# Four of eight key blocks as rounded pairs instead of two, with a new step table and the running sum of the output by accumulating DMA

### Which function is being tuned?

```python
theta = einsum('bhwc,cd->bhwd', x, w_theta).reshape(B, 4096, 32)
phi   = maxpool2x2(einsum('bhwc,cd->bhwd', x, w_phi)).reshape(B, 1024, 32)
attn  = softmax(einsum('bnd,bmd->bnm', theta, phi), axis=-1)
g     = maxpool2x2(einsum('bhwc,cd->bhwd', x, w_g)).reshape(B, 1024, 128)
y     = sigma * (attn @ g) @ w_out + x            # 16 x 4096 x 256

m = mean(y over all pixels);  f = y - m           # f: 256 x 65536
ff = (1 - EPS) * f @ f.T / (n - 1) + EPS * eye(256)
out = inverse(cholesky(ff)) @ f * gamma + beta
```

### Which lines change?

- `is_split` now takes the odd steps: four of eight key blocks. GpSimd still rounds all of them (`e_hi`). The rests (`e_lo`) of the steps 1 and 5 of a tile are computed by VectorE in the step before (`rest_e`), those of 3 and 7 by GpSimd.
- The sum of y for the mean (`y_sum`) is taken by a DMA that accumulates, issued by GpSimd, and not by a GpSimd addition.
- A table (`XHI_STEPS`, `PHI_STEPS`) says in which steps the next image's x is rounded and phi is stacked. ScalarE writes one copy of phi in place of three small copies; a DMA makes the second. sigma is multiplied into w_out once at setup, and the scaling of each tile by it on VectorE falls away.
- Within a step VectorE takes the maximum first, y is rounded at block 7 in place of 5, the rest of g is split off four steps after its rounding, and the last moments of an image move from step 57 to 61.

```diff
@@ stream constants
-    MOMENT_STEPS = (13, 29, 45, 57)
+    MOMENT_STEPS = (13, 29, 45, 61)
+    XHI_STEPS = (4, 10, 14, 20, 26, 30, 34, 42)
+    PHI_STEPS = (6, 12, 16, 22, 24, 34, 36, 40)
@@ setup, vector
+                dve.tensor_scalar(w_o[:, :], w_o[:, :], sig[:, 0:1], None, ALU.mult).then_inc(s_wscaled, 1)
@@ which steps are split
         def is_split(q):
-            return q % 4 == 3
+            return q % 2 == 1
+        def on_vector(q):
+            return q % 4 == 1
@@ sync
+                    def second_phi(k):
+                        buf, place = which(k)
+                        cols = slice(place * P, (place + 1) * P)
+                        sp.wait_ge(s_phihi, k + 1)
+                        sp.dma_start(phi[DA:2 * DA, buf, cols].bitcast(F32),
+                                     phi[0:DA, buf, cols].bitcast(F32)).then_inc(s_phi2[buf], 16)
@@ tensor, attend(q)
-                            pe.wait_ge(s_elo, splits(q + 1))
+                            if on_vector(q):
+                                pe.wait_ge(s_elov, rests(q + 1, True))
+                            else:
+                                pe.wait_ge(s_elo, rests(q + 1, False))
@@ scalar
-                    def stack_phi(k):
+                    def phi_hi(k):
                         act.wait_ge(s_phipool, k + 1)
-                        if k >= 2:
-                            act.wait_ge(s_philo, k - 1)
-                        act.copy(phi_hi[SHIFT:, k % 2, :], phi_pool[SHIFT:, k % 2, :]).then_inc(s_phihi, 1)
-                        act.wait_ge(s_phihi, k + 1)
-                        for m in range(2):
-                            act.copy(phi[m * DA:(m + 1) * DA, buf, cols],
-                                     phi_hi[SHIFT:, k % 2, :].bitcast(F32)).then_inc(s_phi, 1)
+                        act.copy(phi[0:DA, buf, cols], phi_pool[:, k % 2, :]).then_inc(s_phihi, 1)
@@ vector
+                    def rest_e(q):
+                        slot = splits(q) % SPLIT_RING
+                        dve.wait_ge(s_ehi, splits(q + 1))
+                        used = split_before(q, SPLIT_RING)
+                        if used is not None:
+                            dve.wait_ge(s_av, used + 1)
+                        dve.tensor_tensor(e_lo[:, slot, :], e_val[:, q % RING, :], e_hi[:, slot, :].bitcast(F32),
+                                          ALU.subtract).then_inc(s_elov, 1)
@@ vector, weight_scale(t)
-                        dve.wait_ge(s_recip, t + 1)
-                        dve.tensor_scalar(scale[:, t % 2, :], recip[:, t % 2, :], sig[:, 0:1], None,
-                                          ALU.mult).then_inc(s_scale, 1)
@@ vector, the loop over steps
                         t, b = divmod(q, MB)
+                        _n, kind, k = at_step.get(q - 1, (None, None, None))
+                        if kind == "chunk":
+                            maximum(k)
                         if b in (3, 5) and t >= 1:
                             residual(t - 1, b // 5)
-                        if b == 5 and t >= 1:
+                        if b == 7 and t >= 1:
                             split_y(t - 1)
                         if b == 2:
                             weight_scale(t)
                         if b == 0 and t >= 1:
                             split_o(t - 1)
...
+                        if q + 1 < last_q and is_split(q + 1) and on_vector(q + 1):
+                            rest_e(q + 1)
@@ gpsimd
+                        if on_vector(q):
+                            return
                         pool.wait_ge(s_ehi, splits(q + 1))
@@ gpsimd, sum_y(t)
-                        pool.tensor_tensor(y_sum[:, :, :], y_sum[:, :, :], y_val[:, t % 3, :, :],
-                                           ALU.add).then_inc(s_ysum, 1)
+                            pool.wait_ge(s_ysum, 16 * t)
+                        pool.dma_start(y_sum[:, :, :], y_val[:, t % 3, :, :], accum_op=ALU.add).then_inc(s_ysum, 16)
```

More of the change, by code:

```diff
@@ L107, in attention_whitening_kernel @@
         phi = sb("phi", [P, 2, M], F32R)
-        phi_pool = sb("phi_pool", [P, 2, P])
-        phi_hi = sb("phi_hi", [P, 2, P], F32R)
+        phi_pool = sb("phi_pool", [DA, 2, P])
         g_pool = sb("g_pool", [P, MB, P])
@@ L115, in attention_whitening_kernel @@
         total = sb("total", [P, TURNS, NC])
-        scale = sb("scale", [P, 2, NC])
         recip = sb("recip", [P, 2, NC])
@@ L133, in attention_whitening_kernel @@
         s_const0 = sem("s_const0")
+        s_ysum = sem("s_ysum")
+        s_wscaled = sem("s_wscaled")
         s_const = sem("s_const")
@@ L161, in attention_whitening_kernel @@
         s_phihi = isem("s_phihi")
-        s_phi = isem("s_phi")
+        s_phi2 = [isem("s_phi2_0"), isem("s_phi2_1")]
         s_philo = isem("s_philo")
@@ L171, in attention_whitening_kernel @@
         s_elo = isem("s_elo")
+        s_elov = isem("s_elov")
         s_av = isem("s_av")
@@ L176, in attention_whitening_kernel @@
         s_recip = isem("s_recip")
-        s_scale = isem("s_scale")
         s_y = isem("s_y")
@@ L180, in attention_whitening_kernel @@
         s_ylo = isem("s_ylo")
-        s_ysum = isem("s_ysum")
         s_mom = isem("s_mom")
@@ L227, in _ @@
                 dve.wait_ge(s_setup_dma, 16 * SETUP_LOADS)
+                dve.tensor_scalar(w_o[:, :], w_o[:, :], sig[:, 0:1], None, ALU.mult).then_inc(s_wscaled, 1)
+                dve.wait_ge(s_wscaled, 1)
                 tp = [(w_t[:, :, :], slice(k * DA, (k + 1) * DA)) for k in range(3)]
@@ L255, in is_split, with rests @@
         def is_split(q):
-            return q % 4 == 3
+            return q % 2 == 1
+        def on_vector(q):
+            return q % 4 == 1
         def splits(q):
             return sum(is_split(k) for k in range(q))
+        def rests(q, vector):
+            return sum(is_split(k) and on_vector(k) == vector for k in range(q))
         def split_before(q, n):
@@ L314, in stream, with projected @@
             rows = tiles if closing else tiles + 2
+            project_at = {step: k for step, kind, k in items if kind == "project"}
+            def projected(q, steps, later=0):
+                image, step = divmod(q - later, STEPS)
+                if step not in steps:
+                    return None
+                return project_at.get(image * STEPS + PROJ_STEPS[steps.index(step)])
             def half_of(kind, k):
@@ L362, in _ @@
                             load_xt(k)
+                        for k in range(TILES):
+                            second_phi(k)
+                        sp.wait_ge(s_phi2[0], 16 * TILES)
                         for t in range(2):
@@ L371, in _ @@
                         t, b = divmod(q, MB)
-                        _n, kind, k = at_step.get(q - 4, (None, None, None))
-                        if kind == "project" and k + 4 < loads:
+                        k = projected(q, XHI_STEPS, 2)
+                        if k is not None and k + 4 < loads:
                             load_xt(k + 4)
+                        k = projected(q, PHI_STEPS, 1)
+                        if k is not None:
+                            second_phi(k)
                         if b == 5 and t >= 1:
@@ L390, in _ @@
                         sp.wait_ge(s_row[k], 16 * NC * len(range(2 + k, rows, 2)))
+                        sp.wait_ge(s_phi2[k], 16 * TILES * len(range(2 - k, GROUP, 2)))
                 @block.tensor
@@ L446, in scores @@
                             done = TILES * (1 if opening else image)
-                            pe.wait_ge(s_phi, 2 * done)
+                            pe.wait_ge(s_phi2[image % 2], 16 * TILES * (1 if opening else (image + 1) // 2))
                             pe.wait_ge(s_philo, done)
@@ L609, in _ @@
                             if k >= 2:
-                                stack_phi(k - 2)
-                        stack_phi(TILES - 1)
+                                phi_hi(k - 2)
+                        phi_hi(TILES - 1)
                         copy_g(0)
@@ L623, in _ @@
                             exponentiate(q + AHEAD)
[L625 to L636, removed]
+                        _n, kind, k = at_step.get(q - 1, (None, None, None))
+                        if kind == "chunk":
+                            exp_sum(k)
+                        elif kind == "turn_g":
+                            copy_g(k)
+                        elif kind == "project":
+                            theta_hi(k)
+                        k = projected(q, PHI_STEPS)
+                        if k is not None:
+                            phi_hi(k)
+                        k = projected(q, XHI_STEPS)
+                        if k is not None and k + 2 < loads:
+                            split_x(k + 2)
                 @block.vector
@@ L651, in pool_phi @@
                             dve.wait_ge(s_philo, k - 1)
-                        dve.tensor_reduce(pooled(phi_pool[SHIFT:, k % 2, :]),
```

(53 more changed lines are left out.)

### Where does the old version spend its time?

One profiled execution on the slowest core, in us unless ns is written; L12 is line 12 of the kernel. 1 busy time (PEld: TensorE's weight loads), 2 busy tenths in 40 slices (PEclk: granted clock), 3 DMA queues, 4 the chain that ended last, 5 costly groups with the idle time before them and its releaser, 6 DMA issues. The chain is left out here.

```text
span 2709.4 us, 35436 instructions
## 1 busy us (share of the span) xinstructions
PE 2553.2 (94%) x10883; PEld 1837.4 (68%) x10883; DVE 1920.3 (71%) x2505; ACT 1756.6 (65%) x3091; POOL 1471.1 (54%) x1032
## 2 busy tenths in 40 slices
PE   5999999999999999999999999999999995899998
PEld 3666666666666666666666666666666663688887
DVE  7677777777777777777777777777777653566665
ACT  5667676767666676767667677676767660355555
POOL 3566666666666666666666666666656661111111
PEclk8999999999999999999999999999999996899999
DMA  2323233332323232323232323232322223699995
GB/s 83 109 86 96 91 94 94 90 98 75 110 73 103 84 102 86 102 86 102 86 102 86 102 79 108 79 97 83 101 78 79 78 71 140 220 358 355 356 356 216
DMA packets 167875, 338.18 MB, mean 125 GB/s; under 512 B 85280, under 2 KB 85664, under 8 KB 167712
## 3 DMA queue, kind: packets, MB, share of 16 engines
q1 hardware_dynamic: 149280, 269.09, 32.0%
q0 software_dynamic: 18432, 67.12, 6.1%
HBM read 201.66 MB, written 134.22 MB: 124 GB/s over the span
## 5 line engine op out<-in xcount | busy, mean ns | idle before, releaser
L588 ACT ACTIVATE dump<-ps_scores,neg_max 128x1024 bf16<-128x1024 f32 x512 | 570.2, 1114 | 402.0 <-DVE neg_max L689 399.3
L511 PE MATMUL ps_oy<-e_val,g_val 128*128 128x512 f32 x1536 | 786.1, 593 | 0.0
L596 ACT ACTIVATE e_val<-ps_st 128x512 f32<-128x512 f32 x1024 | 589.5, 597 | 261.3 <-PE ps_st L488 257.2
L689 DVE TENSOR_REDUCE neg_max<-ps_scores 128x1 fp32r<-128x1024 f32 x512 | 623.8, 1219 | 64.7 <-PE ps_scores L451 61.8
L451 PE MATMUL ps_scores<-phi,theta 96*128 96x512 f32 x1024 | 526.9, 596 | 6.2 <-ACT dump L588 6.2
L488 PE MATMUL ps_st<-theta,phi 97*128 97x512 f32 x1024 | 450.2, 440 | 52.8 <-ACT e_val L596 48.8
L796 POOL TENSOR_TENSOR x_lo<-x_raw,x_hi 128x1024 fp32r<-128x1024 f32 x126 | 300.2, 2383 | 318.0 <-ACT x_hi L557 318.0
L819 POOL TENSOR_TENSOR y_split<-y_val,y_split 128x1024 fp32r<-128x1024 f32 x127 | 304.3, 2396 | 224.1 <-DVE y_split L738 224.1
L451 PEld LDWEIGHTS ps_scores<-phi,theta 96*128 96x128 f32 x1024 | 195.7, 192 | 253.4 <-issue 234.6
L806 POOL TENSOR_TENSOR e_lo<-e_val,e_hi 128x512 fp32r<-128x512 f32 x256 | 341.4, 1333 | 20.5
L488 PEld LDWEIGHTS ps_st<-theta,phi 97*128 97x128 f32 x1024 | 192.5, 188 | 180.1 <-ACT e_val L596 116.8
(11 more groups left out here) (174 smaller groups left out, 4671.5 us busy)
## 6 DMA issues: line engine op xcount, KB each, us to landing
x_raw<-in_xT SPq DMA_DIRECT2D x128, 512.0 KB, 3.6
x_nat<-in_xN SPq DMA_DIRECT2D x128, 512.0 KB, 5.6
y_spill<-y_val SPq DMA_DIRECT2D x127, 512.0 KB, 2.9
theta<-y_spill SPq DMA_DIRECT2D x64, 512.0 KB, 6.3
y_split<-y_spill SPq DMA_DIRECT2D x64, 512.0 KB, 6.4
out<-y_val POOLq DMA_DIRECT2D x64, 512.0 KB, 6.1
out<-x_nat POOLq DMA_DIRECT2D x64, 512.0 KB, 6.1
theta<-neg_max SPq DMA_DIRECT2D x512, 0.5 KB, 3.2
```

The lines of the kernel that those rows point to most:

```text
L511: pe.matmul(acc, g_val[:, u, b, :], e_val[:, q % RING, :], start=first, stop=last).then_inc(s_av, 1)
L588: act.activation(dump[:, k % 2, :], half_of("chunk", k), ACT.Exp, bias=neg_max[:, t % TURNS, j:j + 1].bitcast(F32), accum_out=total[:, t % ...
L596: act.activation(e_val[:, q % RING, :], ps_st[:, q % 2, :], ACT.Exp).then_inc(s_e, 1)
L689: dve.tensor_reduce(neg_max[:, t % TURNS, j:j + 1], half_of("chunk", k), AX.X, ALU.max, negate=True).then_inc(s_max, 1)
```

### How long did it take before?

| | before |
|---|---|
| median of 3 runs, us | 2711.21 (2710.75 to 2711.45) |
| profiled execution, us | 2711.1 |
| its span, us | 2709.4 |
| TensorE matmul busy | 2553.2 us, 94% |
| VectorE busy | 1920.3 us, 71% |
| ScalarE busy | 1756.6 us, 65% |
| GpSimd busy | 1471.1 us, 54% |
| granted TensorE clock | 0.981 |

### Did it help?

The edit cost 12.0% of the run time.

The changed kernel takes 3034.23 us (3033.57 to 3041.14) against 2711.2 us; the ratio is 1.1197 (95% interval 1.1178 to 1.1217). It is 323 us slower, where 61 us faster were forecast.

What follows compares the result with a forecast made beforehand. It took TensorE to bound the main stage. 2711 - 40 (split blocks) - 25 (waits) + 10 (new waits) was given as 2636, raised to 2650 us for waits likely to come back; range 2620 to 2692.

Steps and rivals of the forecast that it cites:

- what a split block saves: Main stage, TensorE: splitting a block saves 0.16 us, and 256 more blocks are split, 40 us in all.
- less waiting for exponentials: TensorE's 44.6 us of waits for exponentials: step table and small copies taken off ScalarE give 25 us back.
- 2711 - 40 - 25 + 10: Whole kernel: time before, less cheaper blocks and recovered waits, plus new waits; the forecast gave the sum as 2636.
- waits that come back: Main stage: part of the waits likely returns behind a fuller VectorE, so 2636 was raised to 2650 us.
- a subtraction of the same width takes 0.69 us: VectorE's 256 rests, priced at 0.69 us each: 177 us more on an engine 71% busy.
- I charge 10 us: New waits in the main stage: VectorE's 256 rests, each ready one step later, cost 10 us.
- the strongest way to the other side: VectorE's late rests hold TensorE in both steps of every tile: 90 us lost against 65 gained, 2736 us.
- It has more than a tile to land: Accumulating DMA for the sum of y: more than a tile of time to land; no cost was given.

### Why was the prediction wrong?

The forecast was 2650 us, and the kernel takes 3034.2.

**The main cause.** TensorE waits for its helpers, and after many of the longer waits it runs at half clock. Between the profiled executions, 3041.1 against 2711.1 us, the waits in the main stage grew by 233 us (315 against 82 us), and a lower granted clock (mean 0.945 against 0.981) cost 116 us more. The largest single part is that the rests of two blocks per tile are made by VectorE just before they are needed: with all four rests per tile on GpSimd, everything else the same, the kernel takes 2818.5 us, 216 us less. The accumulating DMA is the second part: in the changed kernel with two of eight blocks split and their rests on GpSimd, putting the sum of y back on GpSimd brings 2902.4 us down to 2792.0 us, 110 us less.

**Right: what a split block saves.** The forecast took 0.16 us per block from the distances of matmul starts, 40 us in all. In the changed kernel the same distances hold where nothing waits: a full block with its score chunk fills 1609.66 to 1610.99, 1.33 us, and the three matmuls of a split one 1608.73 to 1609.42, 0.69 us. With the rest of the change in place and all rests on GpSimd, four split blocks take 84 us less than two (2818.5 against 2902.4 us), of which 37 us are left once less waiting and a higher clock are taken off.

**Right in direction, cause not shown: less waiting for exponentials.** 25 us were expected back from the step table and ScalarE's dropped copies. TensorE's wait for exponentials fell from 48.8 to 4.2 us. But a TensorE that waits elsewhere also gives ScalarE time, and the table was not tried alone. With two blocks split and the sum on GpSimd 13.3 us of this wait remain, and with VectorE's rests at the head of its steps it was 82.6 us.

**Wrong: the sum itself.** 2711 - 40 - 25 + 10 is 2656, not the 2636 that the forecast gives. The step from there up to 2650 was meant for waits that come back; with the right sum 2650 holds nothing for them. That is 20 us of a miss of 384.

**Wrong: "a subtraction of the same width takes 0.69 us" on VectorE.** The row it was taken from, the rest of the output, reads one operand from PSUM. The rest of a block reads both from SBUF, while GpSimd works in SBUF too. It took 1254 ns on average. The changed kernel's timeline has both cases, beside GpSimd's work and without it:

```profile
992.45 2.34 POOL L868 TENSOR_TENSOR y_split<-y_val,y_split 128x1024 fp32r<-128x1024 f32 x1
...
993.07 2.28 DVE L740 TENSOR_TENSOR e_lo<-e_val,e_hi 128x512 fp32r<-128x512 f32 x1
994.74 1.07 POOL L852 CAST e_hi<-e_val 128x512 fp32r<-128x512 f32 x1
...
1001.31 0.68 DVE L740 TENSOR_TENSOR e_lo<-e_val,e_hi 128x512 fp32r<-128x512 f32 x1
```

The same instruction takes 2.28 us there and 0.68 us here. Over the changed kernel, 79 of the 256 rests ran while GpSimd was idle and took 0.68 us on average; 168 ran beside its work for nine tenths of their time or more and took 1.53 us on average, up to 2.88. The Trainium skill, GPSIMD Engine Reference, section "Specifications", says that GpSimd's way into SBUF is shared with VectorE and that the two contend when a VectorE instruction has two SBUF inputs. The trace agrees: the rest of the output, with its one operand in PSUM, took 0.69 us beside GpSimd's work as well. The kernel before had a row with both operands in SBUF, a rest of phi of a quarter of the width and on a quarter of the partitions, and it took 1100 ns on average (from 200 to 2450 us):

```profile
L674 DVE TENSOR_TENSOR phi<-phi_pool,phi_hi 32x128 fp32r<-32x128 f32 x112 | 123.2, 1100 | 15.5 <-ACT phi_hi L572 13.7
```

**Wrong, and the step that failed most: "I charge 10 us" for rests that must be ready one step later.** The rests alone held TensorE for 203 us in the main stage. The sum of busy shares hid it: VectorE was 71% busy before and is 69% busy after. What counts is its order. At the first step of a tile the rest stands behind the maximum and behind the rest of the output, which itself waits for ScalarE to finish a row-sum exponential and to round the output; in one such stretch this chain ended at 1613.57 us and TensorE idled 1.77 us for it. The forecast had named this as the strongest way to the other side: rests that come late behind the maximum and the output's rest and hold TensorE in both steps of every tile, at 0.35 us for each of 256, 2736 us in all. The way was real, and its size was not: TensorE waited at one of the two steps, in 97 of 128 tiles for 2.1 us on average, 202 us in all, and next to nothing at the other (3 us). And it came with three more things.

**Missed: the accumulating DMA's neighbours.** "It has more than a tile to land" was true of the transfer (8.4 us, median). But it is issued beside the four row loads of a coming tile, which bring the row maxima into theta. Their median landing went from 3.2 to 6.6 us, and the next tile's first transposed scores wait for them. With two blocks split TensorE lost 112 us to this wait, and 1.6 us with the sum back on GpSimd. In the changed kernel itself only 34 us of it are seen, since TensorE is late already; with VectorE's rests made a step earlier it came out as 87 us. Taking one cause away alone gave only part of the loss back: 94 us with the rests a step earlier (2939.8 us), 68 us with the sum back on GpSimd (2966.5 us).

**Missed: the maximum ahead of the residual.** The second half of the output projection waits until VectorE has read the first half from PSUM and added the residual. VectorE now takes the 1.22 us maximum first, and the wait grew from 12.9 to 70.2 us. It was 2.9 us when the residual was put back ahead, together with earlier rests and the sum on GpSimd (2759.4 us); since the three edits came together, how much of it is the order alone is not shown.

**Missed: the clock.** In the kernel before, the windows of the main stage show a granted clock of 1.00 from 200 to 2200 us, with waits for the exponentials of up to 1.4 us. By its clock record the changed kernel has 59 stretches at the lower level, 1.2 GHz, in its main stage after the start, 222 us together, and in one of them a full float32 pair is recorded with 1.91 us in place of 1.02. Each of the 59 has a single wait of TensorE of 1.76 us or more just before it or at its start. Not every such wait has one: there are 95 such waits. None of the 44 waits of 1.0 to 1.7 us in this kernel has one. The forecast had no term for this; it cost 116 us. The Trainium skill, TensorE: Matmul & The Clock Gate, section "The HAM clock gate", says that the clock has these two levels and that TensorE's own activity decides between them; here the trace agrees: from 1611.0 to 1614.5 us TensorE was busy for 1.73 of 3.50 us, and from 1614.55 to 1617.95 us the granted clock was 0.51.

**What stays open.** Clock and waits were not varied apart from each other, and 21 us of the difference between the profiled executions are in neither. With two blocks split and the sum on GpSimd the kernel is still 80 us slower than before; 36 us more waiting (87 more for residuals, 51 less elsewhere) and 41 us of clock account for most of it, but the new order was not undone alone in that kernel. With rests on GpSimd, the earlier time of the rests and the missing contention on VectorE come together. Four split blocks with both the rests and the sum on GpSimd were not tried, and neither was the accumulating DMA in a step away from the row loads.

### What carries over to other kernels?

When work moves to an engine that "has room", do not price it by busy shares but by its place in that engine's list: find what stands ahead of it, follow each of those to what they wait for, and compare the end of that chain with the moment the bottleneck engine needs the result. Price a VectorE operation by a row with the same memories for its operands and with GpSimd as busy beside it. And where new waits on TensorE are as long as the 95 of 1.76 to 3.2 us here, reckon with a second price, a lower clock: it came with 59 of them and cost 111 us in the main stage, against 233 us of added waiting.

### What did the runs show of the hardware that was not expected?

- VectorE's operations with two SBUF inputs stretch beside GpSimd's work, small ones most: a 32x128 one up to eight times, a 128x512 one from 0.68 to at most 2.88 us, a 128x1024 one from 1.2 to 3.2 us. In the kernel with earlier rests, the sum on GpSimd and the residual ahead of the maximum, the same 32x128 rest of phi takes 2.33 us and then 0.28 us:

```profile
836.38 2.33 DVE L707 TENSOR_TENSOR phi<-phi_pool,phi 32x128 fp32r<-32x128 f32 x1
...
840.60 0.28 DVE L707 TENSOR_TENSOR phi<-phi_pool,phi 32x128 fp32r<-32x128 f32 x1
```

- The rounding of y, one SBUF input and the output in SBUF, stretches too: 0.71 us on average with GpSimd idle and up to 2.10 us beside its work in the changed kernel. The row maximum, which reads PSUM, took 1.22 us in both cases.
- Both sides pay: GpSimd's rounding of a block took 0.61 us alone and 1.07 us beside VectorE's rest of a block (at 994.74 us in the changed kernel).
- A 512 KB accumulating DMA from SBUF to SBUF landed after 8.4 us (median). With it the 0.5 KB row loads on another queue landed after 6.6 us and their issue took 1147 ns (median), against 3.2 us and 601 ns in the kernel before; with GpSimd's addition put back in its place they landed after 3.9 us. The 512 KB loads `x_raw` hardly changed, 3.6 and 3.8 us.
